# Interleaving the attention of the next tile with the FFN matmuls of the current one

## What was changed

The program becomes one pipeline. The weights of FFN2 (w_proj) are now prepared first, in units 0 to 31, with the attention of tile 0 alone between them; then the weights of FFN1 (w_fc) in units 32 to 63, and from the fifth of these on each unit carries one FFN1 chunk of tile 0. The attention of a tile is cut into 29 positions. A tile has 64 pieces: 32 chunks of FFN1 and 32 quarters of FFN2 sums. `place` puts the positions of the next tile's attention behind two of each three pieces, so that positions 22 and up fall into the FFN2 half; for tile 1 they start at piece 26 of tile 0. All engines follow the same list. Memory is laid out anew: wod stays for the whole run, the transposed activations (xn2T) have one buffer and not two, x has a ring of 4 for the attention and one of 3 for the FFN and not one ring of 8. PSUM has one bank for the attention's transposes and scan inputs, two for its output, three for FFN1 (before, two) and two for FFN2 (before, four). The FFN2 result is scaled in place in PSUM.

```diff
--- before.py
+++ after.py
@@ -28,10 +28,27 @@
 NG = NSUB // 2
 G_PER_SEQ = NG // SEQ_PER_CORE
 NT = NSUB // 4
-NU = 64
+NPJ = 32
 NFC = 32
-XRING = 8
-URING = 6
+NU = NPJ + NFC
+NXA = 4
+NXF = 3
+LAG = 4
+LEAD0 = 26
+def slot(u):
+    if u < NPJ:
+        return u % 11
+    if u < NU - 8:
+        return (u - NPJ) % 7
+    return (u - (NU - 8)) % 3
+SLOT = [slot(u) for u in range(NU)]
+USES = [SLOT[:u].count(SLOT[u]) for u in range(NU)]
+PREV = [max([v for v in range(u) if SLOT[v] == SLOT[u]], default=-1) for u in range(NU)]
 
 
 def build_nc():
...
+    wo_s = at(0, "wo_s", [P, DCH, D], F32)
+    wce_s = at(32768, "wce_s", [P, DCH, P], F32)
+    uT_b = at(36864, "uT_b", [NS, H], BF16)
+    fb_b = at(45056, "fb_b", [NS, NS], BF16)
+    wu_w1 = at(49152, "wu_w1", [P, 4, D], F32)
+    wu_r2 = at(R, "wu_r2", [P, 4, D], F32)
+    bo_s = at(R + 16384, "bo_s", [64, D], F32)
+    bias_s = at(R + 20480, "bias_s", [64, D], F32)
+    junk0 = at(R + 24576, "junk0", [P, D], BF16)
+    one32 = at(R + 30720, "one32", [P, P], F32)
+    id32 = at(R + 31232, "id32", [P, P], F32)
...
-    pZ = bank[2]
-    pW = bank[3:5]
-    pY = bank[5:8]
-    pO = [bank[5], bank[6], bank[7], bank[2]]
+    pT = bank[0]
+    pY = bank[1:3]
+    pF = bank[3:6]
+    pO = bank[6:8]
 
...
+    def unit(u):
+        k = SLOT[u]
+        return xf[:, k] if k < 3 else wu_w1[:, k - 3] if k < 7 else wu_r2[:, k - 7]
...
+    def first_pos(u):
+        return u if u < 13 else u - 3 if 16 <= u < NPJ else -1
+    def place(i, unit_no):
+        if i == 0:
+            return unit_no - LEAD0
+        return unit_no // 3 * 2 + unit_no % 3 if unit_no % 3 < 2 else -1
 
...
+        def load_unit(u):
+            if PREV[u] >= 0:
+                sy.wait_ge(v_tn, PREV[u] + 1)
+            sy.dma_start(out=unit(u), in_=unit_src(u)).then_inc(d_u[SLOT[u]], 16)
+        def load_xn2T(i):
+            if i:
+                sy.wait_ge(p_fa, HCH * i)
+            for k in range(2):
+                sy.wait_ge(d_x2s[k], 16 * (2 * i + 2))
+            sy.dma_start_transpose(out=xn2T[:],
+                                   in_=xn2_d[4 * i:4 * i + 4].rearrange("s p d -> (s p) d")
+                                   ).then_inc(d_t, 16)
+        def load_x1(s):
+            k = s % NXF
+            if s == 0:
+                sy.wait_ge(v_tn, NU)
+            if s >= NXF:
+                sy.wait_ge(d_y[k], 16 * (s // NXF))
+            sy.wait_ge(d_x1s[s % NXA], 16 * (s // NXA + 1))
+            sy.dma_start(out=xf[:, k], in_=x1_d[s]).then_inc(d_x1l[k], 16)
...
+        for u in range(8, NU):
+            load_unit(u)
+            if u == NPJ + 9:
+                load_xn2T(0)
         for i in range(NT):
...
+                load_x1(s)
+            if i + 1 < NT:
+                load_xn2T(i + 1)
 
...
+        def spill(grp):
+            for s in (2 * grp, 2 * grp + 1):
+                g.wait_ge(v_a, 2 * s + 2)
+                g.dma_start(out=x1_d[s], in_=xa[:, s % NXA]).then_inc(d_x1s[s % NXA], 16)
+            for s in (2 * grp, 2 * grp + 1):
+                g.wait_ge(a_n2, s + 1)
+                g.dma_start(out=xn2_d[s], in_=xn2[:, s % 2]).then_inc(d_x2s[s % 2], 16)
+        def load_x(i):
+            for s in range(4 * i, 4 * i + 4):
+                k = s % NXA
+                g.wait_ge(a_n2, s - NXA + 1)
+                g.wait_ge(d_x1s[k], 16 * (s // NXA))
+                g.dma_start(out=xa[:, k], in_=x_in[s]).then_inc(d_x[k], 16)
+        def store_y(s):
+            g.wait_ge(v_y, 2 * s + 2)
+            g.dma_start(out=y_out[s], in_=xf[:, s % NXF]).then_inc(d_y[s % NXF], 16)
...
+        for i in range(NT):
+            if i == 0:
+                store_y(0)
+            if i + 1 < NT:
+                spill(2 * i + 2)
+                if i == 0:
+                    store_y(1)
+                spill(2 * i + 3)
+                if i + 2 < NT:
+                    load_x(i + 2)
+            for s in range(4 * i + (2 if i == 0 else 0), 4 * i + 4):
+                store_y(s)
...
+        def attention(pos, t):
+            a, b = 2 * t, 2 * t + 1
+            if pos == 1:
+                rstd1(a)
+            if pos == 5:
+                evict1(2 * a)
+            if pos == 6:
+                evict1(2 * a + 1)
+                rstd1(b)
+            if pos == 9:
+                scan_in(a)
+            if pos == 10:
+                decay(a)
+            if pos == 11:
+                evict1(2 * b)
+            if pos == 12:
+                evict1(2 * b + 1)
+            if pos == 15:
+                scan_in(b)
+            if pos == 16:
+                decay(b)
+            if pos == 19:
+                rstd2(a)
+            if pos == 21:
+                norm2(2 * a)
+            if pos == 22:
+                norm2(2 * a + 1)
+            if pos == 25:
+                rstd2(b)
+            if pos == 27:
+                norm2(2 * b)
+            if pos == 28:
+                norm2(2 * b + 1)
...
+        def relu(i, hc):
+            sc.wait_ge(p_fa, HCH * i + hc + 1)
+            if i and hc == 0:
+                sc.wait_ge(p_fb, 8 * i)
+            if i == 0 and hc == 30:
+                sc.wait_ge(p_sr, 2)
+            sc.activation(out=r2[:, hc], in_=pF[(HCH * i + hc) % 3][:],
+                          func=AF.Relu).then_inc(a_relu, 1)
...
+        for u in range(NU):
+            if u >= NPJ + LAG:
+                relu(0, u - NPJ - LAG)
+            if u:
+                evict_w(u - 1)
+            if u < 30:
+                abs_sum(u + 4)
+            elif 32 <= u < NU - 2:
+                abs_sum(u + 2)
+            attention(first_pos(u), 0)
+            attention(place(0, u - NPJ - LAG), 1)
+        evict_w(NU - 1)
+        for hc in range(HCH - LAG, HCH):
+            relu(0, hc)
+            attention(place(0, hc), 1)
+        for unit_no in range(HCH, 2 * HCH):
+            attention(place(0, unit_no), 1)
+        for i in range(1, NT):
+            for unit_no in range(2 * HCH):
+                if unit_no < HCH:
+                    relu(i, unit_no)
+                if i + 1 < NT:
+                    attention(place(i, unit_no), i + 1)
 
 
...
+        def attention(pos, t):
+            a, b = 2 * t, 2 * t + 1
+            if pos == 0:
+                stats1(a)
+            if pos == 2:
+                norm1(a)
+            if pos == 4:
+                stats1(b)
+            if pos == 7:
+                norm1(b)
+            if pos == 9:
+                sigmoid(a)
+            if pos == 11:
+                scan(a)
+            if 14 <= pos < 18:
+                residual(4 * a + pos - 14)
+            if pos == 15:
+                sigmoid(b)
+            if pos == 18:
+                scan(b)
+                stats2(a)
+            if pos == 20:
+                shift2(a)
+            if 20 <= pos < 24:
+                residual(4 * b + pos - 20)
+            if pos == 24:
+                stats2(b)
+            if pos == 26:
+                shift2(b)
...
+        def square(i, hp):
+            part = r2[:, 2 * hp:2 * hp + 2]
+            ve.wait_ge(a_relu, HCH * i + 2 * hp + 2)
+            ve.tensor_tensor(out=part, in0=part, in1=part, op=ALU.mult).then_inc(v_r2, 1)
+        def output(n):
+            s, half = divmod(n, 2)
+            cols = slice(512 * half, 512 * half + 512)
+            ve.wait_ge(p_fb, n + 1)
+            ve.tensor_tensor(out=pO[n % 2][:], in0=pO[n % 2][:], in1=srow[:, cols],
+                             op=ALU.mult).then_inc(v_om, 1)
+            ve.wait_ge(v_om, n + 1)
+            ve.wait_ge(d_x1l[s % NXF], 16 * (s // NXF + 1))
+            ve.tensor_tensor(out=xf[:, s % NXF, cols], in0=pO[n % 2][:],
+                             in1=xf[:, s % NXF, cols], op=ALU.add).then_inc(v_y, 1)
...
+        for u in range(NU):
+            attention(first_pos(u), 0)
+            attention(place(0, u - NPJ - LAG), 1)
+            ternary(u)
+            if u == 13 or u == 14:
+                for dc in range(4 * (u - 13), 4 * (u - 13) + 4):
+                    wo_by_d(dc)
+            if u == 15:
+                wo_by_wc(0)
+                wo_by_wc(1)
+            if 28 <= u < 32:
+                gated(2 * (u - 28))
+                gated(2 * (u - 28) + 1)
+            if u >= NPJ + LAG and (u - NPJ - LAG) % 2:
+                square(0, (u - NPJ - LAG) // 2)
...
+            if i:
+                for unit_no in range(HCH):
+                    if unit_no % 2:
+                        square(i, unit_no // 2)
+                    if i + 1 < NT:
+                        attention(place(i, unit_no), i + 1)
+            for unit_no in range(HCH, 2 * HCH):
+                if unit_no % 4 == 0 and unit_no > HCH:
+                    output(8 * i + (unit_no - HCH) // 4 - 1)
+                if i + 1 < NT:
+                    attention(place(i, unit_no), i + 1)
+            output(8 * i + 7)
 
...
+        def attention(pos, t):
+            a, b = 2 * t, 2 * t + 1
+            if pos == 4:
```

(139 more changed lines are left out.)

544 lines of the change are left out of this document (176 added, 368 removed).

## The computation

```python
# attention
delta = sigmoid(x @ W_t.T + b_t) * 0.99 + 0.01
Bu    = x @ W_b.T + b_b                               # 16 states
h     = scan(h[t] = exp(A * delta[t]) * h[t-1] + Bu[t])   # along the sequence
y     = (h @ W_c.T + b_c + x * D) @ W_o.T + b_o
# FFN; bitlinear: tern = clip(round(w / scale), -1, 1), scale = mean(|w|) of a row
h = bitlinear(x, w_fc) + gate * (x @ v.T @ fast_b.T @ u.T)
y = bitlinear(relu(h) ** 2, w_proj)                   # w_fc 4096x1024, w_proj 1024x4096
# layer
x = x + attention(layernorm(x))
x = x + FFN(layernorm(x))
```

## The kernel as it stood

| | before |
|---|---|
| time, median | 1348.81 us |
| the profiled execution: time, span of its slowest core | 1351.93 us, 1350.4 us |
| TensorE matmul busy (PE) | 1163.0 us, 86% |
| VectorE busy (DVE) | 533.1 us, 39% |
| ScalarE busy (ACT) | 387.9 us, 29% |
| GpSimd busy (POOL) | 76.8 us, 6% |
| DMA | 123.66 MB, 92 GB/s on average |
| mean granted TensorE clock, as a share of full speed | 0.94 |
| chain of waits that ended last | PE 77%, DVE 10%, issue 7%, DMA 4% |
| two largest lines on the chain | FFN1 matmuls (L697) 33%, FFN2 matmuls (L716) 33% |

### Its profile

One profiled execution on the slowest core, in us unless ns is written; L12 is line 12 of the kernel. 1 busy time (PEld: TensorE's weight loads), 2 busy tenths in 40 slices (PEclk: granted clock), 3 DMA queues, 4 the chain that ended last, 5 costly groups with the idle time before them and its releaser, 6 DMA issues.

```text
span 1350.4 us, 16360 instructions; the slowest of 8 cores (1338.9 to 1350.4 us)
## 1 busy us (share of the span) xinstructions
PE 1163.0 (86%) x5868; PEld 556.7 (41%) x5868; DVE 533.1 (39%) x910; ACT 387.9 (29%) x657; POOL 76.8 (6%) x134
## 2 busy tenths in 40 slices
PE   1657767566577699999999999999999999999996
PEld 0334434333333244444444444444444444444442
DVE  4488888888886212111221222112121222112211
ACT  2246556575664230031032023013003102201300
POOL 2001101111111000000000000000000000000000
PEclk9988877878788799999999999999999999999998
DMA  9535656656552902202201110210220120000000
GB/s 245 172 109 173 217 172 209 212 171 234 168 185 96 223 0 63 94 1 50 75 32 32 66 60 3 91 63 0 63 78 17 34 92 32 1 32 32 1 32 32
DMA packets 66801, 123.66 MB, mean 92 GB/s; under 512 B 38017, under 2 KB 39041, under 8 KB 66706
## 3 DMA queue, kind: packets, MB, share of 16 engines
q1 hardware_dynamic: 50354, 67.65, 17.3%
q0 software_dynamic: 16368, 54.96, 11.2%
HBM read 72.69 MB, written 41.94 MB: 85 GB/s over the span
## 4 chain that ended last, share of the span: by engine, by line
PE 77%; DVE 10%; issue 7%; DMA 4%; ACT 1%; SPq 1%; DVEq 0%; ACTq 0%; POOL 0%; POOLq 0%
PE bank L697 33%; PE bank L716 33%; PE bank L622 7%; DMA wo_s<-woT 3%; DVE bn L489 2%; DVE tern L449 2%; DVE bn L399 1%; PE bank L680 1%; DVE tern L455 1%; DMA xn2T<-xn_d 1%; DVE xr L481 1%; PE bank L624 1%; PE bank L645 1%; PE bank L637 0%; DVE xn L416 0%
## 5 line engine op out<-in xcount | busy, mean ns | idle before, releaser
L697 PE MATMUL bank<-xn2T,w 128*128 128x512 bf16 x2048 | 445.7, 380 | 12.0 <-DMA xn2T<-xn_d 12.0
L716 PE MATMUL bank<-w,r 128*128 128x512 fp8e4 x2048 | 443.3, 379 | 0.0
L387 ACT ACTIVATE r<-bank 128x512 bf16<-128x512 f32 x256 | 152.8, 597 | 686.0 <-PE bank L697 686.0
L697 PEld LDWEIGHTS bank<-xn2T,w 128*128 128x128 bf16 x2048 | 200.9, 98 | 255.7 <-issue 15.7
L716 PEld LDWEIGHTS bank<-w,r 128*128 128x128 bf16 x2048 | 200.4, 98 | 242.0 <-issue 0.6
L572 DVE TENSOR_TENSOR r<-r 128x1024 bf16<-128x1024 bf16 x128 | 88.6, 692 | 352.7 <-ACT r L387 352.7
L587 DVE TENSOR_TENSOR ymul<-bank,srow 128x512 f32<-128x512 f32 x64 | 44.3, 692 | 348.7 <-PE bank L716 348.7
L622 PE MATMUL bank<-wod,xnT 128*128 128x512 bf16 x512 | 143.1, 430 | 17.4 <-DVE xr L481 17.4
L622 PEld LDWEIGHTS bank<-wod,xnT 128*128 128x128 bf16 x512 | 53.8, 109 | 89.4 <-issue 51.4
L309 ACT ACTIVATE junk<-wu 128x1024 bf16<-128x1024 f32 x64 | 67.1, 1048 | 69.3 <-DMA wu<-wfc 42.2
L610 PE MATMUL bank<-xnT,wbt_b 128*128 128x256 bf16 x128 | 29.9, 415 | 61.9 <-ACT xnT L303 61.9
(11 more groups left out here) (72 smaller groups left out, 610.0 us busy)
## 6 DMA issues: line engine op xcount, KB each, us to landing
wu<-wfc SPq DMA_DIRECT2D x32, 512.0 KB, 3.9
x_d<-xr POOLq DMA_DIRECT2D x32, 512.0 KB, 3.4
wu<-wproj SPq DMA_DIRECT2D x32, 512.0 KB, 4.0
xr<-x_d SPq DMA_DIRECT2D x32, 512.0 KB, 3.3
y_out<-xr POOLq DMA_DIRECT2D x32, 512.0 KB, 2.9
xr<-x_in POOLq DMA_DIRECT2D x24, 512.0 KB, 5.4
xn_d<-xn POOLq DMA_DIRECT2D x32, 256.0 KB, 6.2
xr<-x_in SPq DMA_DIRECT2D x8, 512.0 KB, 15.5
```

Source lines behind the costliest of these rows:

```text
L387: sc.activation(out=r2[:, hc], in_=pW[hc % 2][:], func=AF.Relu).then_inc(a_relu, 1)
L697: last = te.matmul(pW[hc % 2][:], w1[:, hc, dc], xn2T[:, i % 2, dc], start=(dc == 0), stop=(dc == DCH - 1))
L716: last = te.matmul(pO[n % 4][:], r2[:, hc, P * k:P * k + P], w2[:, 4 * half:4 * half + 4, hc], start=(hc == 0), stop=(hc == HCH - 1))
```

## A guess before measuring

Weight preparation ahead (VectorE's work, then a cycle between engines), then TensorE under the FFN, were taken to bound the kernel: 140 + 140 + (889 - 49) + 140, 28 us of waits and 5 at the end: 1293 us, between 1255 and 1335.

## Measured

The kernel now needs 1.1% less time.

The changed kernel took 1333.83 us, before 1348.83 us: a ratio of 0.9887 (95% interval 0.9868 to 0.9907). It became faster by 1.1%, where 4.1% was forecast. Some executions of either kernel run with the cores of one die at a lower granted clock and take longer; what follows is read from the others.

The account below looks back on a forecast made before the run.

Parts of the forecast that it names:

- The time behind the weights: From the last unit's weights to the end: 889 us of FFN matmuls less 49, plus 140, 28 and 5 us.
- 49 us that would be hidden earlier: 28 FFN1 chunks of tile 0, 49 us, run inside the cycle of units 32 to 63.
- 20 us of TensorE's attention: Attention moved under the FFN: only TensorE's share costs time, about 20 us a tile, 140 us for seven tiles.
- The mechanism of the waits: TensorE's waits, 28 us, mostly at each group's second transpose, which shares one PSUM bank with the first.
- Units 32 to 63: A cycle through one FFN1 chunk, ReLU, two evictions and small matmuls takes about 4.4 us, 140 us in all.
- the term of the first 32 units: Units 0 to 31: some 2 us each on VectorE, with tile 0's attention, start and output weights about 140 us.
- The rival: Under the FFN, short waits lower TensorE's clock: 10 us lost per tile, about 1360 us; chance of slower 0.07.

## Afterwards

### Why the prediction was right in direction and wrong in size

**The main cause of the measured outcome.** The change took 182.6 us out of the time ahead of the first FFN2 matmul (510.3 to 327.7 us) and put 164.6 us into the time behind it (840.1 to 1004.7 us), so the span fell by only 18.0 us. Of the 164.6 us, 137.4 are TensorE's own work on the attention and 27.2 its idle time: the FFN hides the work that VectorE and ScalarE do for the attention, not that of TensorE. This had been forecast. What had not been forecast is the time ahead, where no engine was full: VectorE, the busiest, worked 107 of the first 178 us and stood for the other 71, in a row of waits. That is 38 us more than the forecast for these units, and so the gain was 15 us and not 56.

**The time behind the weights was right.** The prediction took the 889 us of FFN matmuls as fixed, less 49 us that would be hidden earlier, added 20 us of TensorE's attention for each of seven tiles, 28 us of waits and 5 us at the end, and came to 1013 us from the last unit's weights to the end; it was 1016 us (316 to 1332.4). The mechanism of the waits was right as well: the second transpose of each group waits for the eviction of the first out of their one PSUM bank, 12 times 1.75 us of a total of 30.6. With that transpose and its eviction one position later the 21 us were gone and the stretch from the first to the last FFN2 matmul fell from 996.6 to 973.9 us.

**Units 32 to 63 were right.** A cycle of 4.4 us through FFN1 chunk, ReLU, two evictions and small matmuls gave 140 us; it was 138. The cycle took 4.15 us (chunks began at 207.07, 211.23 and 215.38 us); before it ran so, TensorE waited 4.7 us for the transposed activations and did the first two chunks in 3.57 and 2.51 us, where the later ones took 1.89.

**The step that failed** is the term of the first 32 units: "Units 0 to 31 need on VectorE some 2 us each ..., with tile 0's attention, the start and the output weights about 140 us". It was 178 us, and that is 38 of the 39 us between the forecast of 1293 us and the span of 1332.4. The units' own work was priced rightly: the two comparisons took 0.75 and 1.28 us, 65 us in all. The other 75 us stood in one lump, in which VectorE worked 42 us; so 33 us were left for its idle time, no wait was named for them, and 71 us were there. The stretch was priced by VectorE's work, though the prediction itself calls the first stage a chain between engines, and the profile before showed idle time at the same place. VectorE (the third busy time) worked 42 of the first 80 us before, on the traced core, and 47 to 52 on the others; after the change 37 us:

```profile
0.00:80.00 80.00, 35.12 (x172) 19.34 (x173) 42.14 (x81) 23.15 (x43) 8.94 (x14) 0.98 0.63 185
...
0.00:80.00 80.00, 15.52 (x124) 12.67 (x125) 36.65 (x59) 34.16 (x54) 3.84 (x11) 1.00 0.79 235
```

Three parts of the idle time were measured, each as a mean of eight cores over the stretch from the first transpose to FFN2, 301.7 us. The load of unit 8 stood behind the 4 MB of wo (the attention's output weights) and two loads whose issue took 21.7 us, and ScalarE, and behind it VectorE, stood on it for 14.4 us; with wo loaded in eight parts and unit 8 ahead of it, the stretch was 8.0 us shorter. The f32 product of the output weights (16.4 us of TensorE, 5.6 us of VectorE's idle time) was worth 4.1 us with seven eighths of it left out, in the trace, while the times did not resolve it. VectorE's four waits for the product of the gate, 8.0 us, gave 5.1 us when its scalings came one unit later. With the split load, the later transposes and the later scalings together the kernel took a ratio of 0.9601 to the kernel before, and its span was 1291.2 us. That this is close to the forecast of 1293 is luck: 18 us came from ahead of FFN2 and 23 us from behind it, where the forecast had been right. FFN2 still began at 309.3 us, so about 20 of the 38 us are left. The trace names waits for them: three ahead of the first comparison (5.1, 4.8 and 5.7 us), the scan inputs of tile 0 (8.2 us) and the product (5.3 us). Of these only the product was tried by itself; what the others cost is not shown.

TensorE's low clock, which the second half of this stretch shows, is no large part of the 71 us by the direct way: all of VectorE's waits that TensorE ended there make 17.4 us (8.0, 5.6 and 3.8), whatever the clock. What it may have cost by way of ScalarE was not measured.

The Trainium skill, Perfetto Trace Analysis, DMA Optimizations, says "Splitting DMAs into smaller chunks may allow some to start sooner", and names generally idle DMA engines as the case in which the whole may be done sooner. Here the share of busy DMA was 0.98 from 20 to 40 us and 0.89 from 40 to 60, and the split load paid all the same. The unit that was needed first went ahead with it; whether that order with wo in one piece would have done as much was not tried.

**The rival fell.** The strongest way to the other side was that short waits under the FFN lower TensorE's clock and eat the gain, 10 us a tile. Between 541 and 1225 us the granted clock was 1.00 in five windows of a tile each, with 4.7 us of waits in each. In windows of 20 us it was below 1.00 only from 100 to 220 us (0.50 to 0.96), once behind them (0.91 from 400 to 420 us, after a wait of 2.5 us for the transposed activations) and in the last window, in which the kernel ends. Two timeline lines of the changed kernel show attention output of half a subtile in the low stretch:

```profile
135.09 3.62 PE L776 MATMUL bank<-wod,xnT 128*128 128x512 bf16 x8
139.26 1.89 PE L776 MATMUL bank<-wod,xnT 128*128 128x512 bf16 x8
```

The first came 0.8 us after an idle time of 4.9 us, the second right behind other matmuls; at full clock the line was 1.89 us before the change too. The range, 1255 to 1335 us, held the time only at its upper edge.

**The reach into FFN2.** The change spreads the attention of a tile over two of three pieces, into the FFN2 half. With the attention of tiles 2 to 7 behind every chunk, and so wholly in the FFN1 half, the span was 1332.3 us against 1332.4, with 24.9 us of TensorE's waits against 30.6; its ratio to the kernel before was 0.9924 against 0.9887, with intervals that overlap. Reaching into the FFN2 half is not what made the time.

### What to carry to other kernels

Hiding one stage under another that is full on TensorE costs all of TensorE's share of the hidden stage; forecast that first. Here it was priced to 3 us of 1016. Where no engine of a stretch is full, its length is not the busiest engine's work plus a margin: walk each engine's program order, and ask for every in-order wait what else stands behind it. In the three edits that were tried one by one there, the idle time on the busiest engine was the better price of a piece than its length on the chain, and an upper one: 8.0 us of such idle time gave 8.0 us, 5.6 gave 4.1 and 8.0 gave 5.1, where the f32 product held 16.4 us of the chain and the loads some 33 (21.7 us of issue and 10.9 until unit 8 had landed).

### What the hardware showed that had not been expected

The issue of a load of 4 KB (bo) took 12.75 us of SP's time behind wce, 512 KB in rows of 512 bytes, and wo; with wo split up the same load behind wce still took 11.18 and 10.19 us in the two traces that had it. All loads behind it in SP's program waited for that long. So a load is not cheap to issue because it is small; what holds the issue is not shown.

The granted clock was 0.50, the lower of TensorE's two levels (1.2 GHz), from 160 to 190 us, where TensorE worked in short pieces with gaps of up to 4.5 us between them. The first FFN1 chunk, at 195.75 us, still took 3.57 us, where one at 207.07 us took 1.89. The clock was back at 1.00, 2.4 GHz, from 210 to 230 us, with TensorE busy 14.12 of 20 us and gaps of 1.3 us:

```profile
160.00:190.00 30.00, 12.93 (x89) 8.36 (x88) 22.12 (x40) 14.01 (x21) 3.22 (x6) 0.50 0.57 157
190.00:210.00 20.00, 11.60 (x66) 5.94 (x64) 7.50 (x17) 6.70 (x14) 0.00 (x0) 0.66 0.55 145
210.00:230.00 20.00, 14.12 (x120) 8.12 (x120) 11.51 (x23) 12.29 (x25) 0.00 (x0) 1.00 0.46 140
```

The Trainium skill, Perfetto Trace Analysis, Matmul Optimizations, says that the engine scales its power with its use, so that matmuls should run back to back in batches. These rows agree, as far as a clock speaks for power; the waits of 1.75 us within a full stretch did not lower it.

The column of the granted clock does not tell a slow start. From 20 to 60 us it stands at 1.00, with TensorE busy 8.6 of 40 us, and yet eight transposes took as long there as from 160 to 190 us, at 0.50, and longer than just before 150 us:

```profile
24.35 1.01 PE L807 MATMUL bank<-ident,tern 128*128 128x128 bf16 x8 [24.35 <-DVE tern L642]
...
147.98 0.61 PE L807 MATMUL bank<-ident,tern 128*128 128x128 bf16 x8
...
164.15 1.01 PE L807 MATMUL bank<-ident,tern 128*128 128x128 bf16 x8 [3.52 <-DVE tern L642]
```
